# A fused decoder layer on one core: absorbing the latent-attention weights inside the first front, another row split of the head queries, and 39 expert steps

## The edit

The loads are issued in the order of use, the first sequence's inputs at the front, and the absorbing moves to slots 13 to 28 of the first front, one head in each, with its factors in a ring of four buffers. The 192 rows of the latent query, in two parts of 96 rows until now, are taken as 128 rows and 64 rows: each head query becomes two matmuls over 128 rows and two over 64 rows, the two latter at different row positions of the array and into different banks. Its second matmul waits for the row maximum of the unit in work. The latent's rows are made by two transposes of its columns in place of eight matmuls. The padding of the routed buffer is written before the last sequence's tokens are scattered, in three blocks for each expert. The expert loop has 39 steps.

```diff
-QK = QC // 2
+REST = QC - P
+RING = 4
+ABSORB_FROM = 13
...
-STEPS = (CHOICES * B * T // P + E - 1 + 1) // 2 * 2
+STEPS = CHOICES * B * T // P + E - 1
...
         @block.sync
+            def load_factors(h):
+                sp.dma_start(factors[:, h % RING, :], d["factors"].rearrange("p (h n) -> p h n", h=XH)[:, h, :]).then_inc(s[f"absorb_in_{h % RING}"], 16)
+
+            load(ident, "c_ident", "ident_in")
+            load_context(0)
+            load_tokens(0)
+            load(wkvc.rearrange(flat), "wkvc", "latent_in")
...
+            load(wk.rearrange(flat), "wk", "stream_in_0")
+            load(wv.rearrange(flat), "wv", "stream_in_1")
+            load(wr.rearrange(flat), "wr", "stream_in_2")
+            load(gap.rearrange(flat), "c_gap", "gap_in")
+            load(pick_wide, "c_pick", "consts_in")
+            for h in range(RING):
+                load_factors(h)
...
-            sp.wait_ge(s["absorb_done"], 3 * XH)
-            sp.wait_ge(s["pick_set"], 1)
-            load_tokens(0)
-            load_context(0)
-            load_segments(0)
...
+                    if lead:
+                        for h in range(RING, XH):
+                            sp.wait_ge(s["absorb_mm"], h - RING + 1)
+                            load_factors(h)
...
             store(B - 2, 0)
-            store(B - 1, 1)
...
-                sp.dma_start(xs[bass.ds(first + n * REGION, P), :], zeros).then_inc(s["padded"], 16)
-            sp.dma_start(xs[SPARE:SPARE + P, :], zeros).then_inc(s["padded"], 16)
+                for more in range(0, T + P, P):
+                    sp.dma_start(xs[bass.ds(first + (n * REGION + more), P), :], pad_rows).then_inc(s["padded"], 16)
+            sp.dma_start(xs[SPARE:SPARE + P, :], pad_rows).then_inc(s["padded"], 16)
+            store(B - 1, 1)
             sp.wait_ge(s["scattered"], scatters(B))
             sp.wait_ge(s["table_ready"], 1)
-            sp.wait_ge(s["padded"], 16 * (E + 1))
...
         @block.tensor
-            for h in range(XH):
-                if h % (XH // 2) == 0:
-                    pe.wait_ge(s[f"absorb_in_{h // (XH // 2)}"], 16 * 4)
+            def absorb(h):
+                pe.wait_ge(s[f"absorb_in_{h % RING}"], 16 * (h // RING + 1))
                 if h >= 2:
                     pe.wait_ge(s["absorb_done"], 3 * (h - 1))
...
+                mm(ps[:, b, 0:KVC], f[:, 0:P], uk, start=True, stop=True)
+                mm(ps[0:REST, b, KVC:2 * KVC], f[:, P:QC], uk, start=True, stop=True)
+                mm(ps[:, b + 1, :], uv, f[:, QC + 2 * KVC:HEAD_WORDS], start=True, stop=True).then_inc(s["absorb_mm"], 1)
...
+            def latent_rows(n, m):
+                pe.wait_ge(s["kvcT_ready"], n + 1)
                 for h in range(HALF):
-                    last = accumulate(ps[:, 2, T + h * P:T + (h + 1) * P],
-                                      [(ctxT[:, k, h * P:(h + 1) * P], wkvc[:, k, :]) for k in range(KT)])
+                    last = nc.tensor.transpose(ps[:, 2, T + h * P:T + (h + 1) * P], kvcT[m][:, h * P:(h + 1) * P], ident)
...
             def head_query(i, u, p, alone=False):
...
-                accumulate(ps[:, b, 0:P], [(wqk[0:QK, a, h * KVC:(h + 1) * KVC], q[:, a, :]) for a in range(2)])
+                mm(ps[:, b, T:T + P], wqk[:, h * KVC:(h + 1) * KVC], q[:, 0, :], start=True, stop=False)
+                after(pe, "max_ready", i * UNITS + u - (1 if alone else 0))
+                mm(ps[:, b + 1, T:T + P], wqr[:, h * P:(h + 1) * P], q[:, 0, :], start=True, stop=False)
                 for a in range(2):
-                    last = mm(ps[:, b, P:2 * P], wqr[0:QK, a, h * P:(h + 1) * P], q[:, a, :], start=(a == 0), stop=(a == 1))
+                    rows = slice(a * REST, (a + 1) * REST)
+                    last = mm(ps[:, b + a, T:T + P], wq_rest[rows, h * P:(h + 1) * P], q[rows, 1, :],
+                              start=False, stop=True, tile_position=(a * REST, 0))
                 last.then_inc(s["head_mm"], 1)
...
                     front_b(n, r, 1 - p, u)
+                    if i is None and 0 <= u - ABSORB_FROM < XH:
+                        absorb(u - ABSORB_FROM)
...
         @block.vector
+            def pads():
+                dve.wait_ge(s["x2_stored"], (B - 1) * 16)
+                dve.wait_ge(s["taken_moved"], B - 1)
+                nc.vector.memset(pad_rows, 0.0)
...
+                if u == 12 and n is None:
+                    pads()
...
         @block.gpsimd
+            pool.wait_ge(s["padded"], 16 * (E * (T + P) // P + 1))
             scatter(B - 1)
```

More of the change, by code:

```diff
@@ L40 @@
 KVC, QC = 128, 192
-QK = QC // 2
+REST = QC - P
+HEAD_WORDS = QC + 2 * KVC + C
+RING = 4
+ABSORB_FROM = 13
 LOOKBACK, NEG = 8, -1e30
@@ L177, in program @@
         kept_at = ar.at
-        wqk = tiles(2 * XH * KVC, 2)
-        wqr = tiles(2 * XH * 2 * ROT, 2)
+        wqk = ar.take(XH * KVC)
+        wqr = ar.take(XH * 2 * ROT)
+        wq_rest = ar.take(XH * P)
         qtab = tiles(HALF * 2 * P, HALF)
@@ L188, in program @@
         ctxT = space[:, x3_at:x3_at + KT * T].rearrange("p (k n) -> p k n", k=KT)
[L189 to L194, removed]
+        xres = [tiles(HALF * C, HALF)]
+        kvcT, krT, kvc, q_lat, bias = [], [], [], [q_lat_even], []
+        for odd in range(2):
+            if odd:
+                xres.append(tiles(HALF * C, HALF))
+                q_lat.append(tiles(2 * T, 2))
+            kvcT.append(ar.take(T))
+            krT.append(ar.take(T))
+            kvc.append(tiles(HALF * KVC, HALF))
+            bias.append(ar.take(HALF * T // 2).bitcast(BF16).rearrange("p (k n) -> p k n", k=HALF))
+            factors_at = ar.at if not odd else factors_at
         q_head = [tiles(2 * P, 2) for _ in range(2)]
@@ L208, in program @@
         ap = Arena(space, WORDS)
[L209 to L212, removed]
+        ap.at = factors_at
+        factors = ap.take(RING * HEAD_WORDS).rearrange("p (r n) -> p r n", r=RING)
         assert ap.at <= second_end
[L214 to L217, removed]
+        pick_wide = wvo[:, XH - 3:XH, :].rearrange("p h n -> p (h n)").bitcast(I32)
         def small(name, *shape, dt=F32):
@@ L328, in _ @@
             flat = "p k n -> p (k n)"
[L329 to L351, removed]
             def load_tokens(i):
@@ L368, in store @@
                 sp.dma_start(rows.rearrange("(h p) c -> p h c", p=P), xres[p]).then_inc(s["x2_stored"], 16)
+            def load_factors(h):
[4 more added lines that the diff above has]
+            load(wkvc.rearrange(flat), "wkvc", "latent_in")
+            load(wkr.rearrange(flat), "wkr", "latent_in")
+            load(ktab.rearrange(flat), "c_ktab", "latent_in")
+            load(keys, "c_keys", "latent_in")
+            load_segments(0)
+            load(maa.rearrange(flat), "maa", "front_in")
+            load(w1.rearrange(flat), "w1", "front_in")
+            load(w2[:, 0, :], "w2a", "front_in")
+            load(w2[0:DMIX, 1, :], "w2b", "front_in")
+            load(dw1.rearrange(flat), "dw1", "front_in")
+            load(dw2[0:DDEC + 1], "dw2", "front_in")
+            load(bonus, "bonus", "front_in")
+            load(gam, "gam", "front_in")
+            load(bet, "bet", "front_in")
             load(wk.rearrange(flat), "wk", "stream_in_0")
@@ L372, in _, with front_loads @@
             load(wr.rearrange(flat), "wr", "stream_in_2")
[L373 to L376, removed]
+            load(gap.rearrange(flat), "c_gap", "gap_in")
+            load(pick_wide, "c_pick", "consts_in")
+            for h in range(RING):
+                load_factors(h)
             load(wdq.rearrange(flat), "wdq", "cross_in")
-            sp.dma_start(wqr[0:QK], d["wqr"].rearrange("p (k n) -> p k n", k=2)).then_inc(s["cross_in"], 16)
+            load(wqr, "wqr", "cross_in")
+            load(wq_rest[REST:P], "wqr_rest", "cross_in")
             load(qtab.rearrange(flat), "c_qtab", "cross_in")
-            load(gap.rearrange(flat), "c_gap", "gap_in")
-            sp.wait_ge(s["absorb_done"], 3 * XH)
-            sp.wait_ge(s["pick_set"], 1)
-            load_tokens(0)
-            load_context(0)
-            load_segments(0)
-            def front_loads(n, m, r=None):
+            load(before[:].rearrange("p a n -> p (a n)"), "c_before", "router_in")
+            load(router[:].rearrange("p k e -> p (k e)"), "router", "router_in")
+            load(iota_e[:], "c_iota", "router_in")
+            load(taken[:], "c_first", "router_in")
+            load(first_row[:], "c_first", "router_in")
+            load(steps[:], "c_steps", "router_in")
+            load(ids[:], "c_ids", "router_in")
+            def front_loads(n, m, r=None, lead=False):
                 more = not isinstance(n, int) or n + 1 < B
-                sp.wait_ge(s["kvc_mm"], n + 1)
+                sp.wait_ge(s["kvcT_mm"], n + 1)
                 if r is not None:
@@ L443, in _, with next_rows @@
                 sp.dma_start(m_x[n], xs[bass.ds(row, P), :]).then_inc(s[f"m_x_in_{n}"], 16)
```

(152 more changed lines are left out.)

32 lines of the change are left out of this document (13 added, 19 removed).

## What the kernel has to compute

```python
x = x + _L0_attn_ref(_layernorm(x), ...)          # gated recurrence, 8 heads of 64
x = x + _L0_xattn_ref(_layernorm(x), ctx, itok)   # H, HD, KVC, QC, R = 16, 128, 128, 192, 64
x = x + _L0_ffn_ref(_layernorm(x), ...)           # E, K, I = 8, 2, 352

# _L0_xattn_ref
kv_c = kv @ W_kvc
q_c = q @ W_dq
q_nope, q_rope = q_c @ W_uq, q_c @ W_qr           # both split into 16 heads
k_nope, v, k_rope = kv_c @ W_uk, kv_c @ W_uv, kv_c @ W_kr
q_rope, k_rope = _rope(q_rope), _rope(k_rope)
scores = (einsum(q_nope, k_nope) + einsum(q_rope, k_rope)) * scale
attn = softmax(where(good, scores, NEG))
out = einsum(attn, v) @ W_o
```

## Where the time went without the edit

| what | value |
|---|---|
| time, median of 3 runs | 2277.85 us (2273.71 to 2278.09) |
| profiled execution, its own time | 2272.62 us |
| span of its trace | 2270.8 us |
| TensorE (PE) busy | 2109.2 us, 93% of the span |
| VectorE (DVE) / ScalarE (ACT) / GpSimd (POOL) busy | 955.1 / 578.7 / 382.7 us |
| 0 to 53.5 us: PE busy, granted clock, transfers | 23.62 us, 0.87, 336 GB/s |
| 113 to 180 us (first front, recurrence): PE busy, granted clock | 50.90 us, 0.74 |
| 180 to 210 us (first front, its end): PE busy, granted clock | 20.46 us, 0.61 |
| 440 to 670 us (one stage with front and attention): PE, DVE busy | 221.86 us, 114.79 us |
| 1820 to 1860 us (attention alone): PE busy | 39.24 us |
| 1880 to 1920 us (routing, padding, first rows): PE busy, granted clock | 11.39 us, 0.62 |
| 2040 to 2160 us (expert steps): PE busy | 119.67 us |

### Its profile

How to read it: one execution, slowest core, us unless ns; L and a number is a source line. 1 busy time by engine, 2 the same in 40 slices (tenths; PEclk the granted TensorE clock), 3 DMA queues, 4 the chain that set the end, 5 groups by cost and what they waited for, 6 DMA issues and landing times.

```text
span 2270.8 us, 35542 instructions
## 1 busy us (share of the span) xinstructions
PE 2109.2 (93%) x11660; PEld 1532.7 (67%) x11661; DVE 955.1 (42%) x3159; ACT 578.7 (25%) x1738; POOL 382.7 (17%) x536
## 2 busy tenths in 40 slices
PE   4877999999999998999999999999999994999997
PEld 2555777777777777777777777777777773555554
DVE  0243445534544454445435552555354432222222
ACT  2121233223322322233223222322232231111111
POOL 0121111121102210221022111211220100111111
PEclk8977999999999999999999999999999996999999
DMA  9200110111011101110120012000100503333333
GB/s 317 72 22 28 46 48 1 47 66 38 1 47 66 38 1 48 66 38 1 47 84 20 2 47 84 20 29 19 56 1 18 247 1 141 77 61 60 65 65 60
DMA packets 34224, 124.82 MB, mean 55 GB/s; under 512 B 6221, under 2 KB 6861, under 8 KB 27566
## 3 DMA queue, kind: packets, MB, share of 16 engines
q1 hardware_dynamic: 25454, 99.36, 12.5%
q0 software_dynamic: 8320, 18.94, 4.4%
q10 hardware_dynamic: 288, 4.46, 0.5%
HBM read 97.23 MB, written 25.51 MB: 54 GB/s over the span
## 4 chain that ended last, share of the span: by engine, by line
PE 82%; DVE 8%; issue 4%; DMA 2%; ACT 1%; POOL 1%; SPq 1%; DVEq 0%; POOLq 0%; ACTq 0%
PE ps L462 37%; PE ps L840 7%; PE ps L821 5%; PE ps L601 5%; PE ps L822 5%; PE ps L812 4%; PE ps L528 3%; PE ps L641 3%; PE ps L558 2%; PE ps L828 2%; PE ps L559 2%; DVE space L1259 1%; DVE space L1261 1%; PE ps L573 1%; PE ps L613 1%
## 5 line engine op out<-in xcount | busy, mean ns | idle before, releaser
L462 PE MATMUL ps<-space 128*128 128x256 f32 (+7 forms) x4720 | 1010.9, 354 | 41.7 <-DMA space<-in_ctxT 15.9
L462 PEld LDWEIGHTS ps<-space 128*128 128x128 f32 (+2 forms) x4720 | 723.6, 190 | 254.6 <-issue 121.6
L1104 ACT ACTIVATE space<-space 128x256 f32<-128x256 f32 x256 | 130.1, 508 | 592.6 <-DVE space L1346 581.8
L1346 DVE CUSTOM_DVE_ANT_0 space<-ps,space 128x256 f32<-128x256 f32 x256 | 108.6, 424 | 386.6 <-PE ps L822 373.4
L840 PE MATMUL ps<-space 128*128 128x512 f32 x512 | 265.6, 601 | 0.5 <-ACT space L1115 0.4
L1340 DVE TENSOR_TENSOR space<-ps,space 128x256 f32<-128x256 f32 x256 | 107.6, 420 | 353.1 <-PE ps L812 351.6
L821 PE MATMUL ps<-space 128*128 128x256 f32 x512 | 164.8, 404 | 22.7 <-DVE space L1340 14.6
L1115 ACT COPY space<-ps 128x128 f32<-128x128 f32 x256 | 68.1, 266 | 387.9 <-PE ps L462 387.9
L1640 POOL TENSOR_TENSOR space<-space 128x1024 f32<-128x1024 f32 x40 | 86.9, 2173 | 461.5 <-DVE space L1225 461.5
L812 PE MATMUL ps<-space 96*128 96x128 f32 x1024 | 156.2, 275 | 0.0
L822 PE MATMUL ps<-space 128*128 128x256 f32 x512 | 154.8, 384 | 0.0
(11 more groups left out here) (167 smaller groups left out, 2219.6 us busy)
## 6 DMA issues: line engine op xcount, KB each, us to landing
space<-in_w_experts SPq DMA_DIRECT2D x6, 2176.0 KB, 21.7
space<-routed_tokens SPq DMA_DIRECT2D x42, 258.0 KB, 2.6
space<-in_wk SPq DMA_DIRECT2D x8, 1024.0 KB, 4.9
space<-in_wv SPq DMA_DIRECT2D x8, 1024.0 KB, 5.8
space<-in_wr SPq DMA_DIRECT2D x8, 1024.0 KB, 4.8
space<-in_x SPq DMA_DIRECT2D x16, 512.0 KB, 3.6
space<-in_wg SPq DMA_DIRECT2D x8, 1024.0 KB, 5.7
space<-in_wo SPq DMA_DIRECT2D x8, 1024.0 KB, 4.7
```

The source lines that it names most:

```text
L462: last = mm(dst, a, b, start=(n == 0), stop=(n == len(pairs) - 1))
L1104: fn(prob[u % 2], prob[u % 2], ACT.Exp, bias=negmax[:, u % 4:u % 4 + 1], scale=-1.0, accum_out=psumr[:, u % 4:u % 4 + 1]).then_inc(s["exp_ ...
L1346: nc.vector.tensor_tensor_reduce(out=prob[u % 2], in0=ps[:, score_bank(u, alone), 0:T], in1=bias[p][:, u // XH, :], scale=-1.0, scalar=BIG ...
```

## A guess before measuring

TensorE was taken to bound the kernel, with chains of waits at the two ends. Savings of 40 (head query), 10 (latent rows), 35 (start), 8 and 5 (end) sum to 98, from 2278 to about 2180 us, range 2152 to 2212.

## Measured

New time over old: 0.974, so faster.

The changed kernel takes 2218.11 us (2213.69 to 2222.66, 4 runs) beside 2277.97 us for the kernel before: ratio 0.974, 95% interval 0.9723 to 0.9756. The profiled execution took 2214.52 us, its span is 2212.7 us, 58.1 us less than before. That is faster, but short of the 2152 to 2212 us forecast.

A forecast was written before the change was run, and what follows sets the result against it.

The forecast's parts named there:

- a pair costs about what one costs: Head query: two 64-row matmuls at different row positions take about one matmul's time, from two pairs in 0.55 us.
- 0.18 us saved in each of 256 units: Head query: two full matmuls and one pair take 0.72 us instead of 0.90, 46 us in all before waits.
- 40 us after waits: Head query: of 46 us saved, the new wait for the row maximum gives some back, leaving 40.
- The 0.27 us for a pair: Head query: pair time behind the forecast, which read four 64-row matmuls, in two pairs, as 0.55 us (1003.80 to 1004.35).
- The wait for the row maximum: Head query: strongest case for slower, holding TensorE 0.3 us in each unit (77 us); slower had chance 0.03.
- The latent rows, 10 us: Latent rows: six matmuls fewer for each of eight sequences at 0.225 us, saving 10 us.
- The start: Start of the kernel: context loaded first and absorbing moved into idle TensorE slots, 35 us net saved.
- the 8 forecast: Start: with its context loaded first, the first front starts at about 8 us, 45 us earlier.
- 10 us net inside the front: First front: absorbing (21 us) moves into idle slots, about half hides, some clock may return; 45 us earlier becomes 35 net.
- The end, 13 us: End of the kernel: one expert step less saves 8 us, the last padding write off the chain 5 us.
- the 5 forecast: End: the last padding write, on the chain at 1912.35, leaves it, saving 5 us.
- some: First front: some granted clock, 0.74 to 0.61 there, may return with the absorbing moved in; no separate size given.

## Afterwards

### Why the prediction was wrong

The forecast was 2180 us, 98 us less; measured were 2218.11 us, 60 us less by the medians and 58 us in the profiled spans, on which the terms below rest.

**The main cause: between full matmuls the pair of 64-row matmuls costs more than the two full matmuls that it replaced.** The forecast said that "a pair costs about what one costs", and so 0.18 us saved in each of 256 units, 40 us after waits. That step failed. The 0.27 us for a pair came from a run of 64-row matmuls, in which the array had already changed to 64 rows; in the head query each pair mostly stands alone between full matmuls. There the records show 0.21 us instead of 0.11 us for the step into the pair, for the one between its passes, for the one out of it and for the next: 0.84 us where two full matmuls in its place need 0.67. So most slots bound by TensorE got 0.17 us longer, not 0.18 us shorter (8.81 to 8.97 us in one slot of a stage, 7.54 to 7.71 in another), and all slots but the first two of a stage, with the latent rows, and the fourth to the eighth, where the clock falls at times, grew by 12.4 us together. With the head query alone put back to four matmuls over 96 rows the kernel took 2207.26 us (ratio 0.9686 beside 0.974): the change of the head query, with the absorbing's columns that go with it, costs about 12 us. With the pair replaced by two matmuls over all rows, and all else kept, it took 2197.57 us (0.9652), 20 us less; about 10 of these are found in the slots outside the clock's falls, the other 10 are not located.

The price was to be read in the trace before, at the end of the same run of 64-row matmuls that gave the 0.27 us. Its last pass starts at 1004.91 us, the next full one 0.21 us later:

```profile
1004.91 0.28 PE L583 MATMUL ps<-space 64*128 64x128 f32 x2
1005.12 0.33 PE L828 MATMUL ps<-space 128*128 128x128 f32 x1
```

That the two run side by side was right: with one of them left out the time stayed the same (0.9745), and a second pair directly behind the first added 0.23 us in a unit alone. What was left out of the sum is the price of the change. Three slots of a stage, in which the pair stands right ahead of other 64-row matmuls, show the forecast's saving: two of them fell from 6.07 to 5.85 us.

The 40 us were too many as well: most of a saving in each of 256 units was taken to reach the total. The second pair adds 0.23 us to a unit, 55 to 59 us in 256 of them, and lengthened the kernel by 28 us, so about half of such a time reaches the total.

The Trainium skill, "TensorEngine Tiling (Array Packing)", section Key Properties, states this rule: "Mode switching requires drain: Changing tiling mode (not just tile) drains the TensorE". The trace agrees in that a gap stands at the change and goes where 64-row work follows on, and it gives a size here: the way into the pair and out again takes 0.84 us where four steps of 0.11 us would take 0.45, so a change there and back costs about 0.4 us, more than the two passes (0.22 us) that the pair saves.

**The wait for the row maximum was feared and is nothing.** It holds TensorE 3.6 us in all, in the profiled run.

**The latent rows, 10 us: little came.** The work is gone and shows in its place: the first two of a stage's 32 slots are 7.3 us shorter than before, in the seven stages together. But in the fifth slot, around the routing's matmuls, TensorE's granted clock falls to half for a while in each of the six like stages (7.30 us at 0.77, beside 5.80 us at 1.00 in the kernel with the eight matmuls put back). That kernel took 2218.15 us, no difference, and its fifth slot ran at full clock in five stages of six. Whether the transposes bring the fall about stays open: the kernel before, with the eight matmuls, has it in four stages, and two other kernels with the transposes hardly have it in that slot.

**The start gained 53 us, not 35.** The first front starts at 9.04 us, near the 8 forecast. The absorbing was expected to cost 10 us net inside the front. Instead the front became shorter with it: from its first gram matmul on 77.8 us, and 86.8 us before. The granted clock of that stretch was 0.67 before (122 to 209 us) and 0.98 after. With the absorbing moved behind the front, the stretch took 86.8 us at 0.68 again, and the kernel 2258.59 us. So the work between the waits more than paid for itself; the clock rose with it. The Trainium skill, "TensorE: Matmul & The Clock Gate", section "What's actually happening", puts it so: "the default state is throttled, and activity releases the throttle"; this pair of runs agrees, 0.68 to 0.98.

**The end, 13 us, came as 15.2:** 8.1 us for the step and 7.1 us less wait for the first rows, 2.1 us above the 5 forecast.

In sum, in the profiled spans: the head query missed by about 52 us (12 lost where 40 were to be saved), the latent rows by about 3, and falls of the clock in the fourth to eighth slots and in attention alone took 5; the start gave back 18 and the end 2. Together that is the miss of about 40 us. That the time came out no more than 6 us above the range is luck: the largest term had the wrong sign, and the start, by a return of the clock that the forecast left at "some", covered a third of it.

### What to carry to other kernels

A duration taken from a run of like matmuls holds for a run of them; where a matmul of another row or column size stands between full ones, price the way in and out, from the start of the last full pass before to the second pass after, or set it beside other matmuls of its size. Here, splitting 192 rows as 96 and 96 opened no gap and was faster than 128 and 64 with the 64-row parts side by side. And where TensorE idles at a lowered clock, work put into the gaps may cost less than nothing, as the sixteen heads of absorbing did.

### What was not expected of the hardware

- A matmul of 64 rows between full ones opens about 0.1 us on each of four steps (0.21 us a step for 0.11): into it, between its passes, out of it and the next, whether it is one or a pair. Weights of 96 rows or 96 columns do not: 0.11 us a pass.
- 64 columns do it too: a head of the absorbing takes 1.64 us with parts of 128 and 64 columns, and 1.29 us with two of 96.
- Sixteen heads of absorbing, put into an idling stretch, shortened it by 9 us while the granted clock rose (0.67 to 0.98).
- In four of the eight traces a stage or more holds a stretch of 17 to 21 us at half clock, in one of them at 0.51 with TensorE busy all through (21.00 of 21.00 us), and takes 227 to 234 us instead of about 220; the runs do not show what starts it.
